# One exponential over 308 columns for two of four groups of heads, in the small side attention of a twelve-layer decoder kernel

**Profiler page.** One profiled execution on the slowest core, in us unless ns is written; L12 is line 12 of the kernel. 1 busy time (PEld: TensorE's weight loads), 2 busy tenths in 40 slices (PEclk: granted clock), 3 DMA queues, 4 the chain that ended last, 5 costly groups with the idle time before them and its releaser, 6 DMA issues. The chain is left out here.

```text
span 4000.2 us, 57432 instructions
## 1 busy us (share of the span) xinstructions
PE 3640.9 (91%) x19890; PEld 2557.8 (64%) x19890; DVE 3057.2 (76%) x7071; ACT 2285.9 (57%) x5546; POOL 1405.8 (35%) x896
## 2 busy tenths in 40 slices
PE   6888988999899989999999998788899889989998
PEld 2334334344566778997888896555566568746877
DVE  7999989999787667667888886678577785565776
ACT  7576776776565532223555457678677652254446
POOL 4989888999100000001333323377321200030000
PEclk8988999999999999999999999889999999989999
DMA  4555555667531000000000001000000000100000
GB/s 146 159 153 161 172 154 172 190 180 236 184 89 45 28 24 27 27 11 16 1 1 1 1 1 44 16 1 1 13 2 2 21 25 1 47 0 23 1 1 22
DMA packets 145017, 240.34 MB, mean 60 GB/s; under 512 B 23400, under 2 KB 67696, under 8 KB 142040
## 3 DMA queue, kind: packets, MB, share of 16 engines
q1 hardware_dynamic: 114051, 212.75, 17.4%
q10 hardware_dynamic: 30676, 23.93, 1.8%
HBM read 210.08 MB, written 26.54 MB: 59 GB/s over the span
## 5 line engine op out<-in xcount | busy, mean ns | idle before, releaser
L1315 DVE TENSOR_TENSOR_SCAN db<-PS,db 128x512 f32<-128x512 f32 x512 | 591.7, 1205 | 46.2 <-ACT PS L1280 33.2
L209 PE MATMUL PS<-db,cst 128*128 128x512 f32 x1024 | 500.7, 629 | 25.3 <-DVE db L1320 25.3
L216 PE MATMUL PS<-cst,p 128*128 128x128 f32 (+1 forms) x2880 | 397.5, 284 | 50.0 <-DVE pt L3557 14.4
L2288 POOL TENSOR_TENSOR rb<-rb,tb 128x512 f32<-128x512 f32 x32 | 42.9, 1342 | 1089.4 <-DVE tb L2283 1089.4
L216 PEld LDWEIGHTS PS<-cst,p 128*128 128x128 f32 (+1 forms) x2880 | 333.0, 148 | 124.3 <-issue 58.6
L209 PEld LDWEIGHTS PS<-db,cst 128*128 128x128 f32 x1024 | 202.4, 202 | 288.5 <-issue 236.7
L209 PE MATMUL PS<-xnT,W 128*128 128x256 f32 (+2 forms) x880 | 324.7, 511 | 44.2 <-ACT gate L1112 15.3
L1261 POOL TENSOR_TENSOR db<-W,b 128x1024 f32<-128x1024 f32 x128 | 307.5, 2429 | 60.3 <-DVE W L1197 45.7
L1261 POOL TENSOR_TENSOR db<-du,b 128x1024 f32<-128x1024 f32 x128 | 304.9, 2408 | 40.0 <-PE PS L209 38.5
L209 PEld LDWEIGHTS PS<-xnT,W 128*128 128x128 f32 (+1 forms) x880 | 169.3, 198 | 172.6 <-issue 114.1
L2139 ACT ACTIVATE W<-PS,W 128x512 f32<-128x512 f32 x144 | 98.7, 689 | 288.7 <-PE PS L209 270.9
(11 more groups left out here) (476 smaller groups left out, 8462.9 us busy)
## 6 DMA issues: line engine op xcount, KB each, us to landing
b<-bc_rows SPq DMA_DIRECT2D x256, 256.0 KB, 3.8
c<-bc_rows SPq DMA_DIRECT2D x256, 256.0 KB, 4.0
qk<-fore_qk SPq DMA_DIRECT2D x48, 294.5 KB, 2.9
fore_qk<-W ACTq DMA_DIRECT2D x48, 256.0 KB, 3.5
W<-in_we SPq DMA_DIRECT2D x9, 1024.0 KB, 5.0
W<-in_w SPq DMA_DIRECT2D x50, 128.0 KB, 3.9
fore_v<-W ACTq DMA_DIRECT2D x24, 256.0 KB, 3.4
v<-fore_v SPq DMA_DIRECT2D x6, 1024.0 KB
```

What stands on the lines that cost most here:

```text
L209: ins = T.matmul(out, l, r, start=first and i == 0, stop=last and i == len(pairs) - 1)
L216: ins = T.transpose(bank[0:m, c:c + r], s, ident[0:r, 0:r])
L1315: V.tensor_tensor_scan(db[:, f, r], self.ring.PS[:, self.BANKS[x % 3], r], db[:, f, r], 0.0, ALU.mult, ALU.add).then_inc(self.sc.sem, 1)
L2288: e.eng.tensor_tensor(self.rb[t % 2], self.rb[t % 2], self.tb[t % len(self.tb)], ALU.add).then_inc(self.rg.sem, 1)
```

**Starting point.**

| | before |
|---|---|
| median of 3 runs | 4000.73 us (3993.58 to 4006.89) |
| the profiled execution: its own time | 4001.98 us |
| its span | 4000.2 us |
| mean granted TensorE clock | 0.955 |
| TensorE busy, share of the span | 3640.9 us, 91% |
| VectorE busy | 3057.2 us, 76% |
| ScalarE busy | 2285.9 us, 57% |
| GpSimd busy | 1405.8 us, 35% |

**Reference program.**

```python
q = (query @ Wq.T + bq).reshape(B, T, H, D).transpose(0, 2, 1, 3)   # B 8, T 256, H 16, D 16
k = (key @ Wk.T + bk).reshape(B, S, H, D).transpose(0, 2, 1, 3)     # S 77
v = (value @ Wv.T + bv).reshape(B, S, H, D).transpose(0, 2, 1, 3)
scores = jnp.einsum('bhtd,bhsd->bhts', q, k) * scale
scores = scores + attn_mask[None, None, :, :]
scores = jnp.where(pad, -jnp.inf, scores)
probs = jax.nn.softmax(scores, axis=-1)
out = jnp.einsum('bhts,bhsd->bhtd', probs, v).transpose(0, 2, 1, 3).reshape(B, T, E)
return out @ Wo.T + bo
```

**Modification.** Groups 1 and 3 of every unit take another way. GpSimd subtracts the minima from the whole group (`pool_sub`, behind `pool_norm` in its step), ScalarE takes one exponential over the 308 columns, without a bias and without sums, and VectorE adds up the four sums of each of these groups ahead of the reciprocals. Groups 0 and 2 stay as they were.

```diff
+    WHOLE = (1, 3)
 ...
+        self.sub = E.counted("pool_sub", 2 * N)
 ...
             if 0 <= s - 1 < self.NU:
                 self.pool_norm(e, s - 1)
+            if s + 1 < self.NU:
+                self.pool_sub(e, s + 1)
 ...
+    def heads(self, u, g, part):
+        p, sm = self.p[u % 4], self.sm[u % 4]
+        return (p[:, g, :].rearrange("p (h n) -> p h n", n=S2),
+                sm[:, part, 4 * g:4 * g + 4].unsqueeze(2).to_broadcast([P, 4, S2]))
+
+    def pool_sub(self, e, u):
+        for g in self.WHOLE:
+            pv, m = self.heads(u, g, 0)
+            e.wait_ge(*self.mx(4 * u + g + 1))
+            e.eng.tensor_tensor(pv, pv, m, ALU.subtract).then_inc(self.sub.sem, 1)
 ...
         for g in range(4):
-            e.wait_ge(*self.mx(4 * u + g + 1))
-            for x in range(4):
-                o, i = p[:, g, x * S2:(x + 1) * S2], 4 * g + x
-                ins = e.eng.activation(o, o, ACT.Exp, scale=-1.0, bias=sm[:, 0, i:i + 1], accum_out=sm[:, 1, i:i + 1])
+            if g in self.WHOLE:
+                e.wait_ge(*self.sub(2 * u + self.WHOLE.index(g) + 1))
+                ins = e.eng.activation(p[:, g, :], p[:, g, :], ACT.Exp, scale=-1.0)
+            else:
+                e.wait_ge(*self.mx(4 * u + g + 1))
+                for x in range(4):
+                    o, i = p[:, g, x * S2:(x + 1) * S2], 4 * g + x
+                    ins = e.eng.activation(o, o, ACT.Exp, scale=-1.0, bias=sm[:, 0, i:i + 1],
+                                           accum_out=sm[:, 1, i:i + 1])
             ins.then_inc(self.ex.sem, 1)
 ...
         for i in range(2):
             e.wait_ge(*self.ex(4 * u + 2 * i + 2))
+            g = self.WHOLE[i]
+            e.eng.tensor_reduce(sm[:, 1, 4 * g:4 * g + 4], self.heads(u, g, 1)[0], AX.X, ALU.add).then_inc(
+                e.own, e.up())
+            e.wait_ge(e.own, e.ups)
             e.eng.reciprocal(sm[:, 2, 8 * i:8 * i + 8], sm[:, 1, 8 * i:8 * i + 8]).then_inc(self.rs.sem, 1)
```

More of the change, by code:

```diff
@@ L2977, in pool_made @@
             [P, 2, S2]), ALU.add).then_inc(self.bg.sem, 1)
+    def heads(self, u, g, part):
[7 more added lines that the diff above has]
+            e.eng.tensor_tensor(pv, pv, m, ALU.subtract).then_inc(self.sub.sem, 1)
     def pool_norm(self, e, u):
-        p, sm = self.p[u % 4], self.sm[u % 4]
         for g in range(4):
             e.wait_ge(*self.rs(2 * u + g // 2 + 1))
-            pv = p[:, g, :].rearrange("p (h n) -> p h n", n=S2)
-            e.eng.tensor_tensor(pv, pv, sm[:, 2, 4 * g:4 * g + 4].unsqueeze(2).to_broadcast([P, 4, S2]),
-                                ALU.mult).then_inc(self.pn.sem, 1)
+            pv, r = self.heads(u, g, 2)
+            e.eng.tensor_tensor(pv, pv, r, ALU.mult).then_inc(self.pn.sem, 1)
     def pe_made(self, e, b):
```

**Effect.** Run time stayed within half a per cent, down by 0.39%.

| | before | after |
|---|---|---|
| median of 7 runs each | 4005.25 us (3993.58 to 4013.23) | 3982.85 us (3981.78 to 3985.65) |
| ratio, 95% interval | | 0.9961 [0.9948, 0.9973] |
| span of the profiled execution | 4000.2 us | 3981.0 us |
| TensorE busy | 3640.9 us | 3627.7 us |
| VectorE busy | 3057.2 us | 3072.0 us |

By the ratio in the table the kernel became faster by 0.39%, 15.6 us of 4000.73 (10.8 to 20.8). That ratio is not the quotient of the two medians above, which lie 22.4 us apart (0.9944); the runs of the old kernel alone spread over 20 us. In the profiled executions the difference is 19.2 us.

A forecast was written before the change was run, and what follows sets the result against it. ScalarE was taken as nearest to bounding the layer, busy 15.25 of 16 us in a plain stretch. 13.3 us given back, plus 2 us in stretches with a norm, less 4 us, makes 11 us: 3989 us, range 3978 to 4001.

The forecast's parts named there:

- What ScalarE's relief can give back: In the layer: of 30 us saved on ScalarE, TensorE regains 13.3 us of waits, plus 2 us in stretches with a norm.
- The size of the large exponential: On ScalarE: one exponential over 308 columns takes 0.48 us in place of four of 355 ns, 0.94 us less per group.
- The cost of the added work: VectorE's sums add 0.5 us in each of 8 short steps, 4 us; GpSimd's 32 subtractions, 22 us, cost nothing.
- A single sum: On VectorE: one sum over 308 columns takes about 0.38 us, 0.45 us with its wait, 14 us for all 32.
- The strongest way to the other side: VectorE and GpSimd become the slow circle in every step, 1 us more in 16 units than given back: 4017 us; slower 0.11.

**Why the prediction came out right, and which of its terms did not.**

The forecast was 3989 us, 0.29% faster, with a range of 3978 to 4001 us; measured were 3982.85 us and a ratio of 0.9961, 0.39% faster, with an interval of 0.27% to 0.52%. It held, in part by luck: the cost was set too low, and time behind the layer, which no term of the sum covered, made up for it. The layer's own gain, 7.7 us, is 0.19% of the kernel. Without the rest the kernel would still have ended inside the range, but not near the 0.3% that was forecast.

**Main cause.** ScalarE was the engine that held the layer, and the change takes 29.8 us of exponentials off it (88.2 us in 256 operations before, 44.0 + 14.4 us after). With only this relief, without the subtraction and the sums, the layer fell from 152.8 to 135.8 us, measured from its first copy of the keys to its last copy of the outputs in one profiled execution of each kernel. With the added work it takes 145.1 us. The relief is worth 17.0 us and the added work costs 9.3 us of it, so the layer gives 7.7 us. Of that, 6.8 us are less idle time of TensorE (25.9 to 19.0 us). The two profiled executions differ by 19.2 us; 0.9 us of it lies ahead of the layer and 10.6 us behind it.

**What ScalarE's relief can give back: the total right, its parts not.** The forecast took TensorE's waits for ScalarE's late copies, 13.3 us, and 2 us more, together 15.3 us, instead of the 30 us that ScalarE saves. The relief alone gave 17.0 us. Of these, 11.7 us were idle time of TensorE (25.9 to 14.2 us), with 8.4 us of waits for those copies (13.3 to 4.9 us). The other 5.3 us were busy time for the same 994 matmuls (127.5 to 122.2 us), with TensorE at half clock, 1.2 GHz, for 23.9 us instead of 37.5. The sum had no such term; that the total came out within 2 us is partly luck. In the changed kernel the waits for those copies are 3.8 us.

**The size of the large exponential: right within 0.03 us.** It was put at 0.48 us from the rows for 77 and 512 columns; it took 451 ns. The Trainium skill, page "ScalarE: Activation LUTs", section "What ACT_TABLE_LOAD costs", gives 186 ns plus 0.833 ns for each element without a pointer operand and 280 ns with one; that makes an estimate of 443 ns for 308 columns, and 344 ns for 77 columns with a bias. The trace agrees, with 451 and 348 ns. It also agrees for 308 columns with a bias, 537 ns by that page and 542 ns measured.

**The cost of the added work: the term that failed in size.** The forecast said 4 us for VectorE's sums, 0.5 us in each of eight short steps, and nothing for GpSimd. Taken away one after the other, the sums were worth 7.4 us (145.1 against 137.7 us) and the subtraction 1.9 us (137.7 against 135.8 us), 9.3 us in all. About half of it, 4.8 us, is idle time of TensorE (14.2 to 19.0 us), near the 4 us of the forecast; the other 4.5 us are busy time for the same matmuls (122.2 to 126.7 us), with 30.7 us at half clock instead of 23.9. That half is what the sum left out. A single sum was sized fairly (0.38 us, 14 us in all with the waits; it took 0.44 us, 14.1 us in all), and so was its price in a plain short step: 4.87 us against 4.50 us with the relief alone, 0.37 us where 0.5 us was forecast. The long steps gave a little back, so that in a pair of a short and a long step all the added work cost a quarter of a microsecond (13.54 against 13.28 us; before the change a pair took 14.30 us). The rest lies at the head of the layer (2.8 us by its fourth unit, against the kernel with the relief alone) and in the later units, which also carry the norm for the next layer (from 3.4 us at the eighth unit to 7.2 us at the fourteenth).

The cost also depended on the relief. With the old exponentials kept on ScalarE, the same added work made TensorE wait only 0.2 us longer (25.9 to 26.1 us of idle time), although the layer grew by 5.0 us; the other 4.8 us were busy time for the same matmuls (127.5 to 132.3 us), with 44.4 us at half clock instead of 37.5. With the fast exponentials it made TensorE wait 4.8 us longer: VectorE was then busy for 115.0 of 145.7 us and filled whole steps without a wait. How much of the busy time belongs to the change stays open. Two memsets alone, put at the head of the old kernel's layer, moved TensorE's busy time there from 127.5 to 123.7 us. The whole kernel does not show the 9.3 us either: without the sums it took 3984.76 us, 0.9969 of before, against 0.9961 with them, and with the relief alone 0.9949, where a repeat of the changed kernel had 0.9950.

**What comes behind the layer: not in the forecast.** The forecast let the layers behind it pass their time on unchanged. In the profiled executions they took 1410.9 us instead of 1421.5, 10.6 us less, in a second profile of the same kernel too. That more than made up for the 5.3 us by which the cost had been set too low. TensorE's idle time there did not fall (149.3 and 150.4 us); its busy time for the same 8172 matmuls did, from 1270.1 to 1258.6 us. It ran for 137.8 us at half clock there instead of 157.0 us; 19.2 us less at 1.2 GHz is worth at most 9.6 us at 2.4 GHz, so most of the 10.6 us. The old kernel with nothing added but two memsets at the head of the layer also had 1410.3 us there, in the fastest of its ten runs, with the layer's own time nearly unchanged at 152.2 us. With the relief alone, or with only the sums left out, it was 1421.4 and 1420.7 us, as before. So this gain does not need the new softmax and does not follow from a faster layer. Whether the change makes it more likely stays open: unprofiled runs cannot be cut into layers. The runs of the old kernel spread over 20 us (3993.58 to 4013.23 us) and those of the new one over 4 us (3981.78 to 3985.65 us), which suggests that it does, but no run here shows how.

**The strongest way to the other side, that VectorE and GpSimd become the slow circle: half right.** VectorE did become the slow engine. With all four groups changed, more relief for ScalarE and more load on VectorE, the layer took 148.4 us instead of 145.1 and the kernel 3990.5 us, 6.9 us above the kernel with two groups on the same chip. For two groups the circle was only 4.87 us long in a short step, against 4.51 us before (reciprocals at 2481.71 and 2486.22 us), and the long steps gave back more.

**What to carry to other kernels.**

Price a relief and its cost apart, and the cost on the schedule as it will be with the relief in it: the same sums and subtractions made TensorE wait 0.2 us longer while ScalarE was slow and 4.8 us longer once it was not. Split a layer's time into TensorE's idle and busy time before giving a cause: in four of the comparisons here a third to nearly all of the difference was busy time for the same matmuls, at another clock. When work is moved to free an engine, look for a form that moves nothing: one shared minimum as the bias of the one exponential needs no subtraction, shortens the minima as well, and made the layer 137.5 us and the kernel 3977.36 us, 0.9937 of before, the lowest ratio of all and 6.3 us below the changed kernel on the same chip, where the range of scores between the heads of a group allows it. Where a predicted gain is 0.3%, split the result at a mark in the trace before crediting it: more than half of the difference between these two spans lay in layers that were not touched.

**What the hardware showed that was not expected.**

- The same 8172 matmuls behind the layer took 1270.1 us of busy time in one execution and 1255.7 us in another, with the busy time of the other engines within 0.8 us; the granted clock was 0.94 and 0.95. The Trainium skill, page "TensorE: Matmul & The Clock Gate", section "What's actually happening", says that the gate's windows do not start with the kernel, so that the moment of a change varies. The traces agree that half-clock time varies over the same code: ahead of the layer, where all these kernels are the same, it was 146.8 us in one profile and 170.7 us in another. But two profiles of the changed kernel had the same half-clock time to 0.1 us, in the layer (30.7) and behind it (137.8).
- Half-clock time in the layer mostly went with the layer's length: 23.9 us with the relief alone (135.8 us), 37.5 us before (152.8 us), 44.4 us with the added work alone (157.8 us); with one group changed it was 41.0 us at 152.1 us, and with only two memsets added 30.7 us at 152.2 us. TensorE's busy time for the same 994 matmuls fell from 127.5 to 122.2 us from before to the relief. TensorE's busy time at a low clock is thus no floor for what a faster engine beside it can give.
- Four exponentials of 77 columns with their sums started 0.34 us apart, which is their own length (348 ns), while the read of the accumulator, 0.19 us, overlapped the next one. Operations without a sum did overlap what followed: a single exponential over 308 columns, 0.46 us long, began at 2479.63 us, and the next operation at 2479.99 us. So it held the engine for 0.36 us instead of 1.38 (4 x 0.344).
